# An attention-and-MoE layer on one core: other row counts for small transfers, band rows in another order, and the last attention groups reordered

## The diff under test

The window load takes 128 rows in place of 120, and the load of `x` 112 in place of 108. The store of a group's 108 rows is issued as two transfers of 96 and 12 rows. The band read goes through the blocks' rows in turn (row 0 of each block, then row 1, and so on) instead of block by block, and the turn of the biases on TensorE now multiplies by a permutation in place of the identity, which puts the rows in order. In the last groups VectorE adds the residual of two groups earlier in its order, TensorE turns the output of group `NG - 2` inside the first expert block and not ahead of it, and GpSimd issues its last gathers after the mask of the same step instead of before it.

```diff
+XROWS = -(-GQ // 16) * 16
+OROWS = GQ // 16 * 16
...
+    for first, n in ((0, NODD), (NODD, NEVEN)):
+        for b in range(n):
+            for r in range(CHUNK):
+                c[first * CHUNK + r * n + b, C_BAND + (first + b) * CHUNK + r] = 1.0
...
+            def window_rows(g):
+                return min(P, T - g * GQ + PAST)
+            def x_rows(g):
+                return min(XROWS, T - g * GQ)
...
-                sp.dma_start(win[0:PAST + tokens(g), b, :],
-                             xn_d[g * GQ - PAST:g * GQ + tokens(g), 0:D]).then_inc(s_win[b], 16)
+                sp.dma_start(win[0:window_rows(g), b, :],
+                             xn_d[g * GQ - PAST:g * GQ - PAST + window_rows(g), 0:D]).then_inc(s_win[b], 16)
...
-                sp.dma_start(xw[PAST:PAST + tokens(g), g % NXW, :], x[g * GQ:g * GQ + tokens(g), :]).then_inc(
+                sp.dma_start(xw[PAST:PAST + x_rows(g), g % NXW, :], x[g * GQ:g * GQ + x_rows(g), :]).then_inc(
...
                 src = bd_d[g].rearrange("(n c) f -> n (c f)", c=CHUNK)[:, 0:CHUNK * CTX * H].rearrange(
-                    "n (c f) -> n c f", c=CHUNK)
+                    "n (c f) -> c n f", c=CHUNK)
...
-                sp.dma_start(dst[0:r, 0:half], src[0:NODD, :, half:2 * half]).then_inc(s_band[b], 16)
-                sp.dma_start(dst[0:r, half:2 * half], src[0:NODD, :, 0:half]).then_inc(s_band[b], 16)
-                sp.dma_start(dst[r:GQ, :], src[NODD:GB]).then_inc(s_band[b], 16)
+                sp.dma_start(dst[0:r, 0:half], src[:, 0:NODD, half:2 * half]).then_inc(s_band[b], 16)
+                sp.dma_start(dst[0:r, half:2 * half], src[:, 0:NODD, 0:half]).then_inc(s_band[b], 16)
+                sp.dma_start(dst[r:GQ, :], src[:, NODD:GB, :]).then_inc(s_band[b], 16)
...
-                    sp.dma_start(out[g * GQ:g * GQ + tokens(g), :], res[PAST:PAST + tokens(g), g % 2, :]).then_inc(
-                        s_out[g % 2], 16)
+                    for first, last in ((0, OROWS), (OROWS, tokens(g))):
+                        sp.dma_start(out[g * GQ + first:g * GQ + last, :],
+                                     res[PAST + first:PAST + last, g % 2, :]).then_inc(s_out[g % 2], 16)
...
-                if s >= NG - 1:
-                    gather(s - (NG - 1))
+                if s == NG - 1:
+                    gather(0)
...
+                if s >= NG:
+                    gather(s - (NG - 1))
...
             rest_x(0)
+            residual(NG - 4)
             divided(NG - 3)
             turned_biases(NG - 1)
             split_out(NG - 3)
             masked(NG - 2)
-            residual(NG - 4)
+            residual(NG - 3)
+            masked(NG - 1)
             divided(NG - 2)
             split_out(NG - 2)
-            masked(NG - 1)
-            residual(NG - 3)
             rest_x(1)
...
+                    if not b and j == 0:
+                        turn_out(NG - 2)
...
-                    ins = pe.transpose(moved(psum[:, bank, at + k * GQ:at + (k + 1) * GQ]),
-                                       spread_m[0:GQ, g % 2, HC * k:HC * (k + 1), :].rearrange("p h n -> p (h n)"),
-                                       ident_m[0:GQ, 0:GQ])
+                    ins = pe.matmul(moved(psum[:, bank, at + k * GQ:at + (k + 1) * GQ]),
+                                    spread_m[0:GQ, g % 2, HC * k:HC * (k + 1), :].rearrange("p h n -> p (h n)"), perm_band,
+                                    start=True, stop=True, is_transpose=True)
...
             turn_x(1)
-            turn_out(NG - 2)
             split_done(pe, NSPL - 2)
             gate_up(0)
```

More of the change, by code:

```diff
@@ L87 @@
 C_OUT = C_IN + GK
-C_FIRST = C_OUT + GK
+C_BAND = C_OUT + GK
+C_FIRST = C_BAND + GQ
 NEAR = ((0, 0), (1, 0), (1, 1), (2, 1), (2, 2))
@@ L164, in program @@
         keys_of = const[:, C_REP:C_REP + GK]
-        turns = sb("turns", [P, P + 2 * GK], F32R)
+        turns = sb("turns", [P, P + 2 * GK + GQ], F32R)
         xg_m = sb("xg_m", [P, NXG, DX], F32R, at=xg_at)
@@ L171, in program @@
         perm_out = turns[0:GK, P + GK:P + 2 * GK]
+        perm_band = turns[0:GQ, P + 2 * GK:P + 2 * GK + GQ]
         ring_at = cursor[0]
@@ L177, in program @@
         raw = sb("raw", [P, NST, PC])
-        turns_raw = sb("turns_raw", [P, P + (2 + len(NEAR)) * GK], at=raw_at + 2 * KD * D * 4)
-        near_in = turns_raw[:, P + 2 * GK:P + (2 + len(NEAR)) * GK].rearrange("p (i n) -> p i n", n=GK)
+        turns_raw = sb("turns_raw", [P, P + GQ + (2 + len(NEAR)) * GK], at=raw_at + 2 * KD * D * 4)
+        near_in = turns_raw[:, P + GQ + 2 * GK:P + GQ + (2 + len(NEAR)) * GK].rearrange("p (i n) -> p i n", n=GK)
         vp_raw = sb("vp_raw", [P, 2, KD, D], at=raw_at)
@@ L545, in _ @@
             sp.dma_start(al[:, 0:1], alpha.to_broadcast([P, 1])).then_inc(s_small, 16)
+            def window_rows(g):
+                return min(P, T - g * GQ + PAST)
+            def x_rows(g):
+                return min(XROWS, T - g * GQ)
             def rows_stored(done, g):
                 for i, (first, last) in enumerate(PARTS):
-                    if max(g * GQ - PAST, 0) < last * P and (g + 1) * GQ > first * P:
+                    if max(g * GQ - PAST, 0) < last * P and g * GQ - PAST + window_rows(g) > first * P:
                         sp.wait_ge(done[i], 16)
@@ L624, in _ @@
             for i in range(2):
-                sp.wait_ge(s_out[i], 16 * stores(NG - 1, i))
+                sp.wait_ge(s_out[i], 32 * stores(NG - 1, i))
         @block.gpsimd
@@ L723, in _ @@
             for i in range(2):
-                pool.wait_ge(s_out[i], 16 * stores(NG - 1, i))
+                pool.wait_ge(s_out[i], 32 * stores(NG - 1, i))
             for b in range(NB):
@@ L1024, in _ @@
             dve.wait_ge(s_tr, 16)
-            dve.tensor_copy(turns[:, :], turns_raw[:, 0:P + 2 * GK]).then_inc(s_turns, 1)
+            dve.tensor_copy(turns[:, :], turns_raw[:, 0:P + 2 * GK + GQ]).then_inc(s_turns, 1)
             def positions():
@@ L1272, in residual @@
                 if g >= 2:
-                    dve.wait_ge(s_out[g % 2], 16 * stores(g - 2, g % 2))
+                    dve.wait_ge(s_out[g % 2], 32 * stores(g - 2, g % 2))
                 dve.tensor_tensor(res[0:GK, g % 2, :], psum[0:GK, 7, 0:D], xw[0:GK, g % NXW, :],
```

## The program it belongs to

```python
x = hidden_states                                   # (1, 4096, 256) float32
xn = _layernorm(x)
# attention: 8 heads of 32, chunks of 12 queries that see the 12 keys before the chunk and the 12 of it
q, k, v = xn @ Wq.T, xn @ Wk.T, xn @ Wv.T           # q scaled per head element
matrix_ac = einsum('bnchd,bnkhd->bhnck', q_blocked, k_ctx)
matrix_bd = _rel_shift(einsum('bnchd,phd->bhncp', q_blocked, rel_k))   # 25 positions
attn = softmax(tanh((matrix_ac + matrix_bd) / 50) * 50)
att = einsum('bhnck,bnkhd->bnchd', attn, v_ctx).reshape(...) @ Wpost.T
# experts: 8, hidden 704, top 2 of a softmax router
normed = _rmsnorm(xn)
ffn = xn + alpha * sum_e combine[e] * (silu(gate_e) * up_e) @ down_e.T
return x + att + ffn
```

## Baseline

| | us |
|---|---|
| median of 3 runs | 784.86 (775.19 to 793.69) |
| the profiled execution | 785.49 |
| its span | 783.7 |
| TensorE busy | 754.7 (96%) |
| VectorE busy | 463.8 (59%) |
| ScalarE busy | 353.1 (45%) |
| GpSimd busy | 352.5 (45%) |
| mean granted TensorE clock | 0.979 |

### Profiler output for the unedited kernel

How to read it: one execution, slowest core, us unless ns; L and a number is a source line. 1 busy time by engine, 2 the same in 40 slices (tenths; PEclk the granted TensorE clock), 3 DMA queues, 4 the chain that set the end, 5 groups by cost and what they waited for, 6 DMA issues and landing times.

```text
span 783.7 us, 20600 instructions
## 1 busy us (share of the span) xinstructions
PE 754.7 (96%) x6889; PEld 735.2 (94%) x6889; DVE 463.8 (59%) x1212; ACT 353.1 (45%) x654; POOL 352.5 (45%) x262
## 2 busy tenths in 40 slices
PE   6999999999989999999999999999999999999993
PEld 5898999999989999899999999999999999999993
DVE  4464468789848986455555555555555555555551
ACT  5666776676735677233333333333333333333330
POOL 3645566566634457223333333333444444444422
PEclk9999999999969999899999999999999999999997
DMA  8452689999967682112364463473473563212221
GB/s 260 142 170 82 201 276 323 308 318 309 319 222 237 218 151 58 40 28 42 69 184 96 106 173 71 99 187 67 97 184 71 124 168 58 39 37 46 37 33 20
DMA packets 66459, 111.13 MB, mean 142 GB/s; under 512 B 15561, under 2 KB 48921, under 8 KB 66361
## 3 DMA queue, kind: packets, MB, share of 16 engines
q0 software_dynamic: 19216, 43.31, 22.8%
q1 hardware_dynamic: 33593, 43.78, 19.1%
q10 hardware_dynamic: 13552, 22.69, 8.9%
HBM read 66.89 MB, written 42.88 MB: 140 GB/s over the span
## 4 chain that ended last, share of the span: by engine, by line
PE 93%; DMA 2%; ACT 1%; issue 1%; DVE 1%; SPq 0%; POOL 0%; ACTq 0%; POOLq 0%
PE psum L1394 85%; PE psum L1522 4%; PE psum L1482 1%; DMA out<-spare,sca_i 1%; DMA arena<-bd_d 1%; PE psum L1409 1%; PE psum L1607 1%; PE psum L1598 1%; DMA x_all<-in_x 1%; PE psum L1455 0%; ACT psum L858 0%; DVE arena L1264 0%; POOL out L715 0%; SPq L569 0%; ACT arena L862 0%
## 5 line engine op out<-in xcount | busy, mean ns | idle before, releaser
L1394 PE MATMUL psum<-w_ring,xT 128*128 x1608 | 284.4, 327 | 0.6 <-DVE xT L1218 0.6
L1394 PEld LDWEIGHTS psum<-w_ring,xT 128*128 128x128 f32 x1608 | 258.0, 189 | 0.9 <-issue 0.8
L644 POOL DMA_INDIRECT xg<-xn_d,gat_i x67 | 70.0, 1045 | 248.4 <-DVE spare L1380 210.4
L1394 PE MATMUL psum<-w_ring,hT 128*128 x1139 | 152.0, 287 | 1.5 <-DVE spare L1380 1.0
L1394 PEld LDWEIGHTS psum<-w_ring,hT 128*128 128x128 f32 x1139 | 140.4, 191 | 1.8 <-issue 1.8
L832 ACT ACTIVATE xT<-psum,nwp 128x128 fp32r<-128x128 f32 x134 | 41.9, 364 | 194.0 <-PE psum L1482 170.5
L715 POOL DMA_INDIRECT out<-spare,sca_i x67 | 106.7, 1592 | 39.5 <-issue 20.0
L1202 DVE SCALAR_TENSOR_TENSOR spare<-psum,slot_w,spare 128x704 f32<-128x704 f32 x67 | 63.7, 951 | 72.5 <-PE psum L1394 65.0
L1218 DVE SCALAR_TENSOR_TENSOR xT<-psum,nwp,xT 128x128 fp32r<-128x128 f32 x134 | 40.9, 347 | 107.2 <-ACT xT L832 102.2
L688 POOL TENSOR_TENSOR arena<-arena,const 120x540 f32<-120x540 f32 x38 | 50.7, 1335 | 115.0 <-DVE arena L1264 114.2
L951 ACT ACTIVATE hT<-psum 128x768 fp32r<-128x768 f32 x67 | 54.4, 812 | 100.6 <-PE psum L1522 100.6
(11 more groups left out here) (186 smaller groups left out, 985.7 us busy)
## 6 DMA issues: line engine op xcount, KB each, us to landing
w_split<-w_ring POOLq DMA_DIRECT2D x20, 1088.0 KB, 7.8
w_ring<-w_split SPq DMA_DIRECT2D x40, 544.0 KB
raw<-in_w_raw ACTq DMA_DIRECT2D x20, 544.0 KB, 7.1
w_ring<-in_w_raw ACTq DMA_DIRECT2D x12, 544.0 KB, 5.2
arena<-in_x SPq DMA_DIRECT2D x37, 108.0 KB
out<-arena SPq DMA_DIRECT2D x37, 108.0 KB
arena<-xn_d SPq DMA_DIRECT2D x31, 120.0 KB
bd_d<-arena SPq DMA_DIRECT2D x38, 84.4 KB
```

Source lines behind the costliest of these rows:

```text
L644: pool.indirect_dma_start(out=xg[:, b % NXG, :], out_offset=None, in_=xn_d, in_offset=bass.IndirectOffsetOnAxis(ap=gat_i[:, b:b + 1], axis=0),
L1394: return pe.matmul(out_ap, lhs, rhs, start=first, stop=last)
```

## Expected

TensorE was taken to bound the kernel nearly everywhere, busy 754.7 of 783.7 us. 784.9 - 9.4 (band stall) - 2.0 (last groups' waits) - 1.7 (lower clock) gave about 772; forecast 773 us, range 765 to 785.

## On the chip

New time over old: 1.015, so slower.

| | before | after |
|---|---|---|
| median of 10 runs, us | 782.2 (775.19 to 794.67) | 792.68 (785.35 to 799.6) |
| ratio | | 1.015, 95% interval 1.0099 to 1.0202 |
| profiled execution, us | 785.49 | 783.58 |
| its span, us | 783.7 | 781.8 |

The profiled execution of the changed kernel, 783.58 us, is faster than all ten timed runs of it, while that of before is slower than the median of its ten. The two spans must not be subtracted; the traces are read for what they show inside. A ratio leaves out the executions over 1.5% above the fastest of their own kernel (its slow state), so it is not the quotient of the medians, which is 1.013 here.

A forecast was written before the change was run, and what follows sets the result against it.

The forecast's parts named there:

- The second store adds one issue a group on SyncE's queue: In every group: the added issue was taken to stay hidden, put at no time, though it could push later band reads.
- reading the band by rows, in more parts: Band read: 12 outer parts instead of 4 or 5 bring it sooner, so the 9.4 us stall mostly goes.
- The stall at 218 us: At 218 to 222 us TensorE waited 3.3 us for a band whose read took 7.1 us; worth about 9.4 us.
- The last groups: Ahead of the first expert block: waits of 1.5 and 0.5 us go, and 1.7 us of lower clock after them.
- The cost of a stall at the lower clock: After the 218 us wait, TensorE's group took 13.8 us against 7.7 at a mixed clock, so 6.1 us more.
- the price of 9.4 us: Wait at 218 to 222 us: 3.3 us of waiting plus 6.1 us more for the group after it.
- The strongest way to the other side: Longer issue queue and wider band reads queue behind weight stores: two 9.4 us stalls instead of one, 794 us.

## Afterwards

### Why the prediction of 773 us was wrong

The forecast was 773 us with a range of 765 to 785, faster; the kernel became slower, from 782.2 to 792.68 us, ratio 1.015 (1.0099 to 1.0202). **The main cause is the second store of each group: one more issue on SyncE's in-order queue.** With the store in two transfers alone, the kernel before took 1.0131 of its time (1.0072 to 1.019). With an extra issue of 4 bytes in place of the second store it took 1.0146 (1.0081 to 1.0211), so it is the issue and not its data. With the store in one transfer again, the changed kernel fell from 1.015 to 1.0044 (0.9999 to 1.0088). The quotients of the plain medians are smaller but agree: 1.013 for the change, 1.009 for the split store alone and for the 4 bytes, 1.005 for the change with one store, and 1.006 for the change with the old order of the bands, so that by the medians these last two are not told apart. That the extra issue costs this much is shown by these runs; the way from the issue to the lost time, below, is read from one profile of each kernel.

- **"The second store adds one issue a group on SyncE's queue, which I take to stay hidden": this step failed.** It was put at nothing. SyncE's queue is a loop of its own: a group's band write, the wait for its landing, three reads, then the next group's write. Before, the queue's issues for the window, `x` and the store just fitted into the 3.8 us flight of the write: the first read followed 0.22 us after the landing. A turn, made of flight, delay and three reads, took 7.2 us on the mean, with TensorE's group at 6.9 us where nothing waited; in the changed kernel it took 7.6. The two stores held the queue for 1.7 us a group where one had held it for 0.86 (means from 100 to 240 us), and the first read then followed 0.53 us late, 0.66 with the split store alone, and the band came 0.5 to 0.8 us later. In the kernel before most bands of groups 10 to 24 landed only 0.4 to 1.3 us ahead of ScalarE's use of them, so there was little to give. TensorE's band waits rose from one of 3.3 us to five of 9.1 us in all in the profiled executions, and to four of 10.6 us with the split store alone. These waits vary from one execution to the next, and not with the extra issue alone: the kernel with only its last groups reordered had four of 4.8 us in a run of 779 us. With the two stores moved behind the reads the first read was on time (0.02 us) and the ratio still 1.0192; there the stores stood ahead of the next write and landed later, which once held up the next residual. By which of the waits the extra issue costs most is not settled.
- **That reading the band by rows, in more parts, brings the read sooner and takes the stall away: failed.** The parts did grow, but the flight behind the last issue stayed (3.23 us before, 3.15 after), and a first read costs 769 ns to issue at the least in place of 629. With the old order of the bands put back alone the ratio was 1.0102 (1.0061 to 1.0142), if anything faster than the change, though the two intervals overlap. The Trainium skill, "DMA: Bandwidth & Descriptors", section "Why a DMA increments its semaphore by 16 and not by 1", says that a transfer takes the largest number of DMA engines up to 16 that divides its outer sizes on both sides, each engine posting a completion of its own. The traces agree in their count of small packets: by that rule the store in 96 and 12 rows has 28 completions where 108 rows have 12, which makes 602 more in all with the last, shorter group (592 and 10), and the kernel with the store alone in two has 16163 packets under 512 B against 15561, which is 602 more.
- **The stall at 218 us was read as the fault of one slow read: that was half of it.** The read was slow, 6.4 us from its last issue to its landing against 3.2 on the mean. But it was also late, because the loop had no slack: for the group ahead of the wait and for the one waited for, the first read followed 1.66 and 0.91 us after the landed write, already in the kernel before. From one group's copy to the next took 7.2 us there on the mean from 100 to 224 us, and 7.7 us in the changed kernel from 100 to 230. A view of the queue's own rows would have shown window, `x`, store and reads in one line with the write's flight as the only room.
- **The last groups: the waits went, the gain is likely and not shown.** The forecast had 2.0 us of waits and 1.7 us of lower clock to gain. Both waits went, but one of 0.7 to 0.8 us for the last band came in their place. From the last band write to the end the span took 475.1 us in place of 479.2, or 4.1 us less; with that part alone 475.9 and a ratio of 0.9971 (0.9927 to 1.0015), an interval that reaches over 1. In the change with one store, which has the new order too, that stretch took 479.6 us, with 10.3 us at the lower clock in it. Whatever was gained was outweighed: the kernel as a whole lost 1.5% of 782 us, 12 us, so the part ahead of the last groups lost 12 to 16 us by my estimate from these numbers.
- **The cost of a stall at the lower clock: right in kind.** A wait of TensorE can be followed by a stretch at 1.2 GHz in place of 2.4, and so cost more than itself. In the profile of the kernel with the split store alone, TensorE's granted clock from 100 to 180 us was 0.92 and its band waits were 10.6 us, while with the last groups alone it was 1.00 and 4.8 us. The Trainium skill, "TensorE: Matmul & The Clock Gate", section "Part 1: The HAM clock gate (the "warmup" mystery)", describes these two states, the slower one following idle time. The trace agrees in part: the changed kernel had waits of 2.2 and 2.6 us near 130 and 140 us and stayed at full clock from 100 to 180 us, so not every wait is charged, and the price of 9.4 us that the forecast put on a stall would be too much for these.
- **The strongest way to the other side was named, 794 us by a longer issue queue and wider band reads.** Its time came within 2 us of the measured one, and its first half was the cause. That the number fits is luck in part: it was made of two stalls of 9.4 us, while the changed kernel's profile has five waits of 9.1 us in all, at a mean clock of 0.988. And the range given ended at 785, below the measured time. The error was to take the queue's issues as running beside TensorE at no cost, and not to add up one turn of the loop.

Left open: whether the loads of 128 and 112 rows cost anything (not tried alone), what the order of the bands costs, and why the write's flight is at times 5.7 to 8.1 us in place of 4.1, as ahead of three of the changed kernel's waits.

### What to carry to other kernels

Before adding an issue to an in-order DMA queue, add up one turn of that queue: every issue in it, plus each flight it waits for, and compare it with the period of the engine that bounds the kernel. Where a queue writes to DRAM and reads back, the other issues are free only as long as they fit into the write's flight; one more of half a microsecond a group can cost the whole kernel 1.5%, however few bytes it moves. Splitting a transfer so that its parts divide evenly is bought with an issue, and the issue can be dearer than the evenness.

### What the runs showed of the hardware that was not expected

- An issue's time on SyncE's queue stretches where the traffic is dense. The transfer of 4 bytes took 0.52 us on the mean from 100 to 240 us and 0.27 elsewhere, 1.58 at the most; the second of the band's reads took 597 at the least and 1919 at the most in the kernel before. The store's issue took 0.86 us on the mean from 100 to 240 us, where the DMA engines were busy for over 90% up to 220 us, and 0.38 elsewhere. The Trainium skill, "DMA: Bandwidth & Descriptors", section "Issuing engines are not separate DMA queues", calls the sequencer's time to start a transfer "usually small relative to the DMA itself". These small transfers differ: before, a turn of the loop spent 3.2 us issuing three reads whose flight behind the last issue was 3.2 us.
- The spread of one kernel's runs (775 to 795 us before) is wider than the effect of most parts of this change. The profiles hold band waits of 3.3 us in all in a run of the kernel before of 785 us, and of 10.6 us in one of 796 us of the kernel with the split store alone, at mean clocks of 0.979 and 0.975. I take the spread to be these waits' coming and going, but no run isolated that.
